# A block of two attentions and two feed-forwards: other places for the scale split, the halvings, two weight pieces and the opening of the second attention

## What was changed

The scales are rounded to their high part by an integer addition and a mask, before their largest is known, and the low part is a subtraction; ScalarE applies the power of two later. The first attention's halvings stand beside their products, the reduction of the largest scale stands between the products of stage 1, and the first branch is turned within the sums of stage 3. Ten matmuls whose result isn't used follow the first transposes. Two of the five early weight pieces move into the feed-forward, and the late pieces start one round earlier. In the second attention the first keys are projected by halves of the rows, their low part is made on VectorE instead of GpSimd, row scores come between the picks, and the first row of maxima is stored between two spills.

```diff
-SPLIT_BITS = 15
+ROUND, KEEP = 0x4000, -0x8000
...
-        LATE_AT = dict(zip(range(2, NCH), range(EARLY, len(PIECES))))
+        LATE_AT = dict(zip(range(1, NCH), range(EARLY, len(PIECES))))
...
-        def halve(dve, stage):
+        def halve(dve, stage, parts=None):
 
-            for n in HALVED[stage]:
+            for n in HALVED[stage] if parts is None else parts:
...
-                sp.wait_ge(s["scales_split"], 1)
+                sp.wait_ge(s["scales_scaled"], 1)
                 sp.dma_start(split_scales.rearrange("m a (b n) -> (a b) m n", n=2 * P),
...
                     nc.scalar.activation(score[br][:], score[br][:], ACT.Exp, scale=scale_a
                                          ).then_inc(s["a_exp_ready"], 1)
+                    if br == 0:
+                        act.wait_ge(s["scales_split"], 1)
+                        act.wait_ge(s["scale_powers_set"], 1)
+                        for m in range(3):
+                            for x, part_ in enumerate((split_high, split_low)):
+                                ins = nc.scalar.activation(split_pair[:, m, x], part_[:, m], ACT.Copy,
+                                                           scale=rpow2[:, m:m + 1])
+                        ins.then_inc(s["scales_scaled"], 1)
...
-                for n in range(1, EARLY):
+                for n in range(1, EARLY - 2):
                     widen_codes(act, n)
...
                 ins.then_inc(s["a_xt_ready"], 1)
+                keep_clock(bank(5), 10)
...
+                def first_branch_turned():
+
+                    pe.wait_ge(s["conv_bias_taken"], 1)
+                    pe.wait_ge(s["a_branch_ready"], 1)
+                    for g in range(WG):
+                        j, h = divmod(g, HALVES)
+                        ins = nc.tensor.transpose(bank(4 + h)[0:BLK, j * P:(j + 1) * P],
+                                                  xbr[0][:, g].rearrange("p a b -> p (a b)"), ident)
+                    ins.then_inc(s["a_branch_t_ready"], 1)
...
                         ins.then_inc(s["a_summed"], 1)
+                        if stage == 3 and n == 1:
+                            first_branch_turned()
...
-                pe.wait_ge(s["scale_max_spread"], 1)
-                nc.tensor.matmul(bank(3)[:, P:P + 3], ones[:], smax_diag[:], start=True, stop=True
-                                 ).then_inc(s["scale_max_all"], 1)
                 for stage in range(4):
                     sums(stage)
                     if stage == 0:
+                        pe.wait_ge(s["scale_max_spread"], 1)
+                        nc.tensor.matmul(bank(3)[:, P:P + 3], ones[:], smax_diag[:], start=True, stop=True
+                                         ).then_inc(s["scale_max_all"], 1)
...
-                def split():
-
-                    high, low = (split_pair[:, :, x] for x in range(2))
-                    link(nc.vector.tensor_tensor(raw_scales, raw_scales, rpow2[:].unsqueeze(2).broadcast_to([P, 3, P]),
-                                                 ALU.mult))
-                    link(nc.vector.tensor_scalar(split_part, raw_scales, 2.0 ** SPLIT_BITS + 1, None, ALU.mult))
-                    link(nc.vector.tensor_tensor(low_f32, split_part, raw_scales, ALU.subtract))
-                    link(nc.vector.tensor_tensor(high, split_part, low_f32, ALU.subtract))
-                    nc.vector.tensor_tensor(low, raw_scales, high, ALU.subtract).then_inc(s["scales_split"], 1)
+                def round_scales():
+
+                    link(nc.vector.tensor_scalar(split_high.bitcast(i32), raw_scales.bitcast(i32), ROUND, None, ALU.add))
+                    link(nc.vector.tensor_scalar(split_high.bitcast(i32), split_high.bitcast(i32), KEEP, None,
+                                                 ALU.bitwise_and))
+
+                def split_scales_():
+
+                    nc.vector.tensor_tensor(split_low, raw_scales, split_high, ALU.subtract).then_inc(s["scales_split"], 1)
...
-                products(dve, 0, range(WG // 2))
+                products(dve, 0, range(2))
                 dve.wait_ge(s["raw_scales_in"], 16 * 3)
                 nc.vector.tensor_reduce(smax[:], raw_scales, AX.X, ALU.max, apply_absolute_value=True
                                         ).then_inc(s["scale_max_ready"], 1)
-                products(dve, 0, range(WG // 2, WG))
+                products(dve, 0, range(2, 4))
+                round_scales()
+                products(dve, 0, range(4, 6))
+                split_scales_()
+                products(dve, 0, range(6, WG))
+                halve(dve, 0)
+                products(dve, 1, range(WG // 2))
                 scale_max_own()
-                halve(dve, 0)
+                products(dve, 1, range(WG // 2, WG))
+                dve.wait_ge(s["scales_split"], 1)
+                softmax(0)
                 scale_powers()
-                split()
-                products(dve, 1)
-                softmax(0)
                 probabilities(0)
...
-                products(dve, 3)
-                halve(dve, 3)
+                products(dve, 3, range(4))
+                halve(dve, 3, (1,))
+                products(dve, 3, range(4, 6))
+                halve(dve, 3, (2,))
+                products(dve, 3, range(6, WG))
+                halve(dve, 3, (3,))
                 centre_projection()
...
                 decode_codes(dve, link, 2)
                 weights(dve, 1)
-                decode_codes(dve, link, 3)
-                weights(dve, 2)
-                decode_codes(dve, link, 4)
...
-                weights(dve, 3)
+                weights(dve, 2)
...
+                    if not last:
+                        widen_codes(act, EARLY - 2 + n)
...
-                    pe.wait_ge(s["codes_decoded"], EARLY - 1)
+                    pe.wait_ge(s["weight_lo_ready"], EARLY - 2)
                     keep_clock(bank(0), 11)
...
-                    weights(dve, EARLY - 1)
+                    decode_codes(dve, link, 3)
                     ln_apply(s, dve, X, parts[0], 0)
...
                     ln_apply(s, dve, X, parts[1], 1)
+                    decode_codes(dve, link, 4)
                     low_parts(1)
+                    weights(dve, 3)
...
                     if not last and i in LATE_AT:
                         decode_codes(dve, link, LATE_AT[i])
+                    if not last and i == 0:
+                        weights(dve, EARLY - 1)
...
-            return ring * (n % 2) if n < PAIRED else 0
+            return (6, 0, 2)[n] if n < 3 else 0
...
-                spill_out(2)
+                spill_out(2, (0,))
                 max_row(0)
+                spill_out(2, (1,))
                 spill_out(3)
...
-                for t in range(4):
+                for t in (0, 2, 3):
...
+                def project_keys(half, swaps=(0, 1)):
+
+                    for swap in swaps:
+                        ins = three(in_order(turn_bank(1, swap))[:, half],
+                                    lambda a, kt: (wb_hi, wb_lo)[a][:, kt, 2 + swap, 0:P],
+                                    lambda a, kt: in_order((xh, xl)[a][:, kt, :])[:, half],
+                                    half=half if swap == 0 else None)
+                        if half:
+                            ins.then_inc(s["b_qk_projected"], 1)
 
                 project(0)
+                project_keys(0, (0,))
                 transpose_rows(s, pe, by_half, halves[1], 1)
-                project(1)
+                project_keys(0, (1,))
+                project_keys(1)
                 project(2)
...
-                        pe.wait_ge(s["b_picked_out"], (3, 5, 6, 6)[n])
+                        pe.wait_ge(s["b_picked_out"], (2, 3, 6, 6)[n])
+                    if n == 0:
+                        pe.wait_ge(s["b_rope_sum"], 6)
...
+                for which, n in PICK_ORDER[0:4]:
+                    pick(which, n)
                 pe.wait_ge(s["b_max_row_in"], 32)
                 row_scores(0)
+                for which, n in PICK_ORDER[4:]:
+                    pick(which, n)
                 row_scores(1)
+                max_turn(0)
 
                 pe.wait_ge(s["b_picked_out"], len(PICK_ORDER))
                 project(3)
-                max_turn(0)
                 row_scores(2)
...
-                for t in range(3):
-                    rope_sums(t)
-                    rope_add(t)
+                rope_sums(0)
+                rope_add(0)
+                low_parts(1)
+                rope_sums(1)
+                rope_add(1)
+                rope_sums(2, (0,))
+                dve.wait_ge(s["b_hi_ready"], 2)
+                dve.wait_ge(s["b_lo_ready"], 1)
+                nc.vector.tensor_tensor(rl[:, 1], qf[:, 1], rh[:, 1], ALU.subtract).then_inc(s["b_lo_ready"], 1)
+                rope_sums(2, (1,))
+                rope_add(2)
...
+                max_lo(0)
                 dve.wait_ge(s["b_qk_projected"], 8)
                 rope_sums(3)
-                max_lo(0)
```

(61 more changed lines are left out.)

## The program it belongs to

```python
x = x + attn_a(layernorm(x))        # windowed attention over 16-channel tokens
x = x + ffn(layernorm(x))           # 4-bit weights
x = x + attn_b(layernorm(x))        # 16 heads of 16, rotary positions, causal
x = x + ffn(layernorm(x))

def dequant_nvfp4(W_packed, scales, block=32):
    vals = NVFP4_LUT[codes(W_packed)]                  # codes 0..15 to 0, 0.5, 1 ... -6
    return vals.reshape(N, K // block, block) * scales[:, :, None]

def ffn(x):                         # 256 -> 2048 -> 256
    gate, up = x @ Wg.T, x @ Wu.T
    return (gelu_tanh(gate) * up) @ Wd.T

def _branch(q, k, v, cw, cb):       # one half of attn_a's channels, windows of 8
    attn = softmax(q * scale @ k.T)
    return attn @ v + depthwise_conv(v, cw) + cb
```

## Where the time went without the edit

| what | value |
|---|---|
| time, median of 2 runs | 244.7 us (243.48 to 245.93) |
| the profiled execution's own time | 245.84 us |
| its span, slowest core (core 2) | 244.1 us |
| spans of the eight cores | 237.5 to 244.1 us |
| busy: TensorE, VectorE, ScalarE, GpSimd | 208.8, 163.5, 95.5, 37.2 us |
| chain that ended last: TensorE, VectorE, DMA, ScalarE | 47%, 22%, 10%, 8% of the span |

### Profiler output for the unedited kernel

How to read it: one execution, slowest core, us unless ns; L and a number is a source line. 1 busy time by engine, 2 the same in 40 slices (tenths; PEclk the granted TensorE clock), 3 DMA queues, 4 the chain that set the end, 5 groups by cost and what they waited for, 6 DMA issues and landing times.

```text
span 244.1 us, 4188 instructions; the slowest of 8 cores (237.5 to 244.1 us)
## 1 busy us (share of the span) xinstructions
PE 208.8 (86%) x1620; PEld 149.9 (61%) x1620; DVE 163.5 (67%) x397; ACT 95.5 (39%) x156; POOL 37.2 (15%) x41
## 2 busy tenths in 40 slices
PE   8498697969607399999989999899989977999994
PEld 3287597968502187656545656446757752788883
DVE  3555989994998846678878446885957575243333
ACT  2345011004713114553555534126578982333231
POOL 3100000000300110000000000322389872000000
PEclk9979999988975589999999999999999955999999
DMA  6680024530045520000000000003510000000001
GB/s 136 169 258 27 18 79 131 181 146 0 3 45 84 162 97 3 0 1 3 0 0 1 3 0 8 1 13 108 129 46 5 2 4 0 4 0 3 0 3 43
DMA packets 17691, 11.68 MB, mean 48 GB/s; under 512 B 9587, under 2 KB 15235, under 8 KB 17667
## 3 DMA queue, kind: packets, MB, share of 16 engines
q1 hardware_dynamic: 17094, 11.08, 16.6%
q10 hardware_dynamic: 576, 0.32, 0.6%
HBM read 9.81 MB, written 1.57 MB: 47 GB/s over the span
## 4 chain that ended last, share of the span: by engine, by line
PE 47%; DVE 22%; DMA 10%; ACT 8%; issue 7%; POOL 2%; SPq 1%; ACTq 0%; POOLq 0%; DVEq 0%
PE banks L1041 20%; PE banks L1067 9%; DVE arena L471 6%; DMA bd<-in_a_qkv_blocks 3%; DMA arena<-mxh 3%; PE banks L1419 3%; PE banks L648 2%; PE banks L1493 2%; ACT arena L1381 2%; DMA xna<-scratch 2%; ACT arena L998 2%; PE banks L689 2%; DMA scratch<-arena 2%; DVE arena L1155 1%; PE banks L295 1%
## 5 line engine op out<-in xcount | busy, mean ns | idle before, releaser
L1041 PE MATMUL banks<-row_memory,w_hi 128*128 128x256 f16 (+1 forms) x280 | 57.5, 315 | 0.3 <-ACT row_memory L984 0.2
L1138 DVE TENSOR_TENSOR arena<-arena 128x512 f16<-128x512 f32 x24 | 16.6, 692 | 34.5 <-ACT arena L998 34.5
L1067 PE MATMUL banks<-w_hi,arena 128*128 128x256 f16 x192 | 35.0, 273 | 1.0 <-ACT arena L998 0.8
L1041 PEld LDWEIGHTS banks<-row_memory,w_hi 128*128 128x128 f16 x280 | 27.3, 98 | 13.8 <-ACT row_memory L984 1.7
L284 PE MATMUL banks<-w_hi 128*128 128x512 f16 x70 | 23.3, 477 | 10.9 <-DVE mag L392 9.5
L1041 PE MATMUL banks<-row_memory,w_lo 128*128 128x256 f16 (+1 forms) x140 | 32.5, 314 | 0.0
L689 PE MATMUL banks<-arena,con 128*128 128x128 f32 x200 | 25.8, 286 | 6.0 <-DVE arena L471 3.9
L689 PEld LDWEIGHTS banks<-arena,con 128*128 128x128 f32 x200 | 24.4, 200 | 6.7 <-DVE arena L471 4.1
L991 ACT ACTIVATE arena<-banks,c_ge 128x512 f32<-128x512 f32 x24 | 16.4, 683 | 29.5 <-PE banks L1041 29.4
L1067 PEld LDWEIGHTS banks<-w_hi,arena 128*128 128x128 f16 x192 | 18.7, 98 | 6.6 <-ACT arena L998 2.4
L402 ACT ACTIVATE mag<-mag 128x1024 f16<-128x1024 fp8e4 x12 | 12.7, 1055 | 25.0 <-DVE mag L392 25.0
(11 more groups left out here) (184 smaller groups left out, 321.9 us busy)
## 6 DMA issues: line engine op xcount, KB each, us to landing
arena<-split_scales SPq DMA_DIRECT2D x12, 256.0 KB
arena<-in_b_qkv_t SPq DMA_DIRECT2D x1, 1280.0 KB, 6.1
row_memory<-in_x SPq DMA_DIRECT2D x4, 128.0 KB, 2.8
con<-in_consts SPq DMA_DIRECT2D x1, 512.0 KB, 9.0
row_memory<-in_x_rows SPq DMA_DIRECT2D x1, 512.0 KB, 9.4
scratch<-arena SPq DMA_DIRECT2D x4, 128.0 KB, 4.2
xna<-scratch SPq DMA_DIRECT2D x4, 128.0 KB
arena<-spill SPq DMA_DIRECT2D x2, 256.0 KB, 3.6
```

Source lines behind the costliest of these rows:

```text
L1041: ins = nc.tensor.matmul(o[:, g * rows:(g + 1) * rows][:, cols], w[:, c:c + P], xx[:, kt, cols], start=n == 0, stop=n == 3 * KT - 1)
L1067: ins = nc.tensor.matmul(down_tile(j), v[i % R][:, g * rows + j * P:g * rows + (j + 1) * P], w[:, c:c + D], start=False, stop=end and v is ...
L1138: nc.vector.tensor_tensor(il[i % R], inter[i % R], ih[i % R], ALU.subtract).then_inc(s["inter_lo_ready"], 1)
```

## A guess before measuring

VectorE was taken to pace the first attention up to the token store. Gains of 6.3 us there, 0.3 us in the feed-forward's opening and 1.4 us in the second attention made 8.0 us: 244.7 - 8.0 = 236.7 us, between 232 and 241.

## Measured

Run time went down by 1.4%.

| what | before | after |
|---|---|---|
| time, median | 245.63 us (243.33 to 246.99, 21 runs) | 242.96 us (239.91 to 244.52, 22 runs) |
| the profiled execution's own time | 245.84 us | 239.91 us |
| its span, slowest core | 244.1 us (core 2) | 238.1 us (core 7) |
| spans of the eight cores | 237.5 to 244.1 us | 235.7 to 238.1 us |
| busy: TensorE, VectorE, ScalarE, GpSimd | 208.8, 163.5, 95.5, 37.2 us | 206.7, 163.4, 96.9, 35.4 us |

The ratio after to before is 0.9856, 95% interval 0.9821 to 0.9890: 3.5 us less (0.0144 x 245.63), interval 2.7 to 4.4 us. It leaves out executions in which one die ran slower, so it is not the quotient of the two medians. The forecast was 8.0 us less.

What follows compares the result with a forecast made beforehand.

Steps and rivals of the forecast that it cites:

- the feed-forward's opening: Feed-forward's opening: a weight product before the row scaling, 0.69 us twice, gives way to a decode of about 1 us, saving 0.3 us.
- The first attention, forecast 6.3 us: First attention: 4.3 us off VectorE's path to the token store, and last sums ending about 2 us earlier than that shift gives.
- the wait for the largest scale: First attention: VectorE's 2.57 us idle before the reduction of the largest scale gets filled by halvings and products.
- one us of splitting: First attention: of five scale-splitting operations on VectorE, 2.6 us, three stay at 1.6 us, so 1.0 us goes.
- the wait for the exponential: First attention: VectorE's 0.70 us wait for the exponential gets filled by the scale powers.
- last sums that start between the halvings: End of first attention: TensorE's sums start in its 1.94 us wait and end about 2 us earlier than the shift alone gives.
- VectorE's part: First attention: two filled waits, 2.57 and 0.70 us, and 1.0 us less scale splitting take 4.3 us off VectorE's path.
- The rest moves under TensorE's work: Feed-forward: beyond the 0.3 us saved in its opening, the moved work is hidden under TensorE's work, with no cost counted.
- The scales are wanted late enough: First attention into feed-forward: scales are stored some 4 us later but wanted late enough, with no cost counted.
- The second attention, forecast 1.4 us: Second attention: keys' low part, 1.17 us, leaves GpSimd for VectorE, half the key projection runs earlier; 1.4 us to first picked heads.
- The ten clock matmuls: Opening projections: named as a danger that holds them up, within the 241 us case; no separate size or chance given.
- The forecast's own way to little gain: Whole kernel: matmuls delay projections, scales and feed-forward rounds return 4 us, second attention stays transfer-bound: 241 us; 0.18 for within 2%.

## Review

### Why the prediction was wrong in size, though right in direction

The forecast was 8.0 us less, 236.7 us, between 232 and 241. The kernel took 242.96 us in the median, 3.5 us less than before (1.4%); the forecast had given a gain within 2% a chance of 0.18.

**What set the outcome.** The gain lies in the first attention: 6.5 us from first products to first token sum (52.87 to 46.39 us, mean of eight cores), and with that part of the change alone the kernel took 241.79 us, not to be told from the whole change. The largest loss is in the first feed-forward's loop, 2.07 us on every core (59.56 to 61.63 us from first gelu to finished rows). It was made by starting the late weight pieces, those that are made in the loop's rounds, one round earlier: with only that number put back, the stage took 59.8 us (and the kernel 239.66 us).

By stages the profiled executions differ by 3.9 us, mean of the cores. Of the 8.0 us forecast, 2.07 are missing in the loop, which was to cost nothing, 1.6 in the second attention (1.4 forecast, 0.2 lost), 0.4 in the return of the tokens and 0.2 in the feed-forward's opening (0.3 forecast, 0.09 measured, less than the cores differ); the first attention brought 0.2 more than forecast.

**The first attention, forecast 6.3 us: right in mechanism, in its size partly by luck.** The forecast added up the wait for the largest scale (2.57 us), one us of splitting, the wait for the exponential (0.70 us) and about 2 us for last sums that start between the halvings. The profile after shows no wait in the first two places and 0.40 us instead of 1.94 ahead of the last sums. VectorE's part, forecast 4.3 us, came to 4.5 us in the mean. In the last sums 2.0 us came, but only 1.2 us where TensorE ran at a granted clock of 1.00, and 2.8 us on the four cores where it had been at 0.79 and no longer was. The forecast had read its rows on one of these four, where the three groups of sums took 5.08 us and not 3.45, and had not counted the clock. Over the whole stage the gain is 5.2 us on the cores that had taken 51.5 us, and 6.9 to 8.1 us on those with 53.2 to 54.4, whose clock had dropped in the opening or in the last sums.

**"The rest moves under TensorE's work", forecast as free: the step that failed most.** It counted VectorE's busy time, which had room, and not the order of work. A late piece links decode, widening, gelu and product of two in-order engines into a ring of 4.5 us a round against TensorE's 3.90. Before, the third gelu came 1.3 us behind the second, with the ring starting after it; with the change the ring stands ahead of it and it comes 4.7 us behind (84.78 to 89.50). TensorE, with less work in hand, then ran dry in five rounds instead of two. With the old starting round the loop lost only 0.2 us, though two weight pieces had still moved into its beginning.

**"The scales are wanted late enough": the step overlooked who shares the transfers.** The weights did get them in time: in the profile after, VectorE waits for no load of the scales in the feed-forward, on any core. But the token store moved up, by 6.5 us in the mean, and the scales are stored later, at 30.6 to 32.4 us against 25.4 to 30.4 before (3.9 us in the mean, as forecast), so the loads and the token store now meet. In the mean the return of the tokens cost 0.41 us more; on the slowest core of the profiled execution it took 12.8 us where the longest before was 11.4, and 14.3 to 15.8 us on the worst cores of two other kernels with the same first attention. The slowest of eight cores is what is timed. The Trainium skill, "DMA: Bandwidth & Descriptors", section "Queues, rings and completion order", says that an issuing engine such as SyncE has one row of rings, one ring on each of the 16 DMA engines, and that on each of these descriptors are consumed in ring order. Both transfers here are issued by SyncE, and the trace agrees: where the loads were unfinished the tokens' way to memory took 7.63 and 10.14 us instead of 4.07, and all of the difference lies ahead of the first store's landing. No run moved the loads alone, so the cause of the longer returns is read from profiles and not shown by an experiment.

**The second attention, forecast 1.4 us: right at its place, worth nothing at the end.** The maxima do come 2.2 us sooner. But counted from the finished rows, the fourth projection starts only 0.3 us sooner (17.66 to 17.38 us), because more work now stands ahead of it in TensorE's queue, the turning of the first maxima (0.42 us by the run that put it back) and row scores; and the fifth row scores, with the first column scores behind them, wait for a later maximum (0.63 us of idle time). With this part alone the kernel took 245.3 us against 245.42. Nor does mending the opening help: with the column scores moved ahead the first exponential came 1.3 us sooner and the third only 0.3. The third exponential waits for its own column scores. Before, these waited for a row of maxima that came by DMA (3.32 us in the chain); after, they stand in TensorE's queue behind other scores and seven matmuls whose result isn't used. The forecast followed the path to the first picked heads and not on to the loop.

**The ten clock matmuls** (their result isn't used; they follow the first transposes), named as a danger, were neither a loss nor a gain in time: without them the stage took the same 46.3 us, and the kernel 241.71 us. They did hold the clock, at 1.00 from 12 to 18 us on all 40 cores of the kernels that have them against 0.72 and 0.79 on two of eight without; VectorE, busy 19.6 of the 20 us behind the opening on one of these two, set the pace either way.

The forecast's own way to little gain (241 us) came nearer to the outcome than its sum: crowded rounds and later scales did take back 2.5 us, though not the 4 us named, and the second attention brought nothing.

### What to carry to other kernels

Work moved "into the room" of a loop costs by its place in the order, not by its busy time: follow the ring of waits that it closes between in-order engines, and don't start such rounds while TensorE has little work in hand (here one round later gave back 1.86 us; later still wasn't tried). When a stage is shortened, look at what else is on the transfers at the time to which its store moves up; the load that used to be over may now be in front of it. Opening a stage sooner doesn't shorten it if its loop waits for something else; look at what the third iteration waits for, not the first. And read the rows of a forecast on more than one core: the slowest one may owe its time to a lower clock that the change doesn't aim at.

### What the runs showed of the hardware

TensorE's granted clock differed between the cores of one execution of the same program before: 1.00 on core 0 and 0.73 on core 2 from 12 to 18 us, and 0.79 on core 2 from 50 to 58 us where core 0 had 1.00, a mean of stretches at the lower level (1.2 GHz) and the upper (2.4 GHz). TensorE had been busy 6.23 of the 7 us ahead of that on core 0, 3.78 on core 2, whose inputs came later. In the last sums (36 to 44 us behind the first products) the clock was 0.79 on four of eight cores before, and again on four of eight with the second attention's part alone; TensorE had idled 1.94 us right ahead of these sums, on core 0 (1.00) as on core 2 (0.79). With the new first attention it was 1.00 from 18 to 50 us on all 48 cores of six kernels, the one without the ten matmuls among them.

The spread copies of the scales ran at very different rates for the same DMA share: in one execution after, from 46 to 50 us, 86 GB/s at 0.51 on core 7 and 193 GB/s at 0.53 on core 4, though both cores had stored their scales at 31.0 us. In the mean of the cores, from 5 to 15 us behind the first of these loads, the rate was 134 GB/s before and 107 after. The cores store their scales within 1.8 us of each other after the change, and 5 us apart before (25.4 to 30.4 us); whether that is the reason wasn't tried.
